# The first expert slots in another order: multiplication, gelu, cast, and the wait for the second layer's weights

**Profiler page.** How to read it: one execution, slowest core, us unless ns; L and a number is a source line. 1 busy time by engine, 2 the same in 40 slices (tenths; PEclk the granted TensorE clock), 3 DMA queues, 4 the chain that set the end, 5 groups by cost and what they waited for, 6 DMA issues and landing times. The chain is left out here.

```text
span 374.7 us, 9279 instructions
## 1 busy us (share of the span) xinstructions
PE 351.1 (94%) x2523; PEld 303.8 (81%) x2523; DVE 322.0 (86%) x632; ACT 275.7 (74%) x758; POOL 207.5 (55%) x231
## 2 busy tenths in 40 slices
PE   7999788799989999999899899989999999999986
PEld 2788434399989999999899799989889778788875
DVE  3997689858999999999789979997985799999665
ACT  3887945557687878787777867877885887777861
POOL 3899000653233357666676758877787438884210
PEclk9999899969999999999999999999999999999999
DMA  6832937544344455545545564556452102220001
GB/s 192 223 113 57 373 126 211 153 123 136 108 140 106 150 148 149 151 140 150 152 143 149 148 170 137 157 153 151 130 147 75 42 0 58 56 60 28 30 28 58
DMA packets 45521, 47.01 MB, mean 125 GB/s; under 512 B 6928, under 2 KB 33712, under 8 KB 45216
## 3 DMA queue, kind: packets, MB, share of 16 engines
q1 hardware_dynamic: 40288, 36.88, 32.9%
q0 software_dynamic: 4320, 8.86, 9.8%
q10 hardware_dynamic: 864, 0.69, 0.7%
HBM read 32.89 MB, written 13.50 MB: 124 GB/s over the span
## 5 line engine op out<-in xcount | busy, mean ns | idle before, releaser
L467 POOL DMA_INDIRECT xg<-xn_rows,slot_tok x71 | 71.3, 1004 | 98.3 <-PE banks L523 56.3
L562 ACT ACTIVATE xT<-banks,b1T 128x128 f32<-128x128 f32 x284 | 81.6, 375 | 23.3 <-PE banks L533 23.3
L484 POOL DMA_INDIRECT qk_exp<-expert_rows,ranki x64 | 78.3, 1224 | 19.1 <-issue 19.1
L545 PE MATMUL banks<-w_sb,xT 128*128 x568 | 80.6, 285 | 0.0
L533 PE MATMUL banks<-xgT,w 128*128 128x128 f32 x568 | 76.6, 279 | 0.0
L545 PEld LDWEIGHTS banks<-w_sb,xT 128*128 128x128 f32 x568 | 70.1, 194 | 1.3 <-issue 0.2
L533 PEld LDWEIGHTS banks<-xgT,w 128*128 128x128 f32 x568 | 70.6, 195 | 0.0
L679 DVE TENSOR_TENSOR cq<-banks,phi 128x360 f32<-128x360 f32 (+1 forms) x96 | 47.4, 548 | 17.4 <-PE banks L668 17.4
L651 DVE TENSOR_TENSOR low<-outer,high 128x1152 fp32r<-128x1152 f32 x32 | 43.5, 1360 | 6.2 <-ACT high L645 6.1
L688 DVE TENSOR_REDUCE sums<-cq 128x144 f32<-128x1152 f32 x32 | 42.9, 1342 | 0.1
L645 ACT CAST high<-outer 128x1152 fp32r<-128x1152 f32 x32 | 36.9, 1154 | 4.9 <-DVE outer L634 3.1
(11 more groups left out here) (206 smaller groups left out, 707.1 us busy)
## 6 DMA issues: line engine op xcount, KB each, us to landing
w<-in_L_ffn_W SPq DMA_DIRECT2D x71, 256.0 KB
expert_rows<-ye SPq DMA_DIRECT2D x71, 64.0 KB, 1.6
expert_rows<-x_sb SPq DMA_DIRECT2D x2, 2048.0 KB, 9.9
x_sb<-in_L_attn_x SPq DMA_DIRECT2D x8, 256.0 KB, 4.4
xn_rows<-xn SPq DMA_DIRECT2D x8, 256.0 KB, 2.4
w_sb<-in_L_ffn_W SPq DMA_DIRECT2D x8, 256.0 KB, 4.0
out<-outer SPq DMA_DIRECT2D x7, 256.0 KB, 2.2
xg<-xn_rows,slot_tok POOLq DMA_INDIRECT x71
```

Source lines behind the costliest of these rows:

```text
L467: pool.indirect_dma_start(out=xg[n][:, :], out_offset=None, in_=xn_dram, in_offset=bass.IndirectOffsetOnAxis(ap=slot_tok[:, j:j + 1], axis ...
L484: pool.indirect_dma_start(out=y_moe[:, i, k, :], out_offset=None, in_=y_dram, in_offset=bass.IndirectOffsetOnAxis(ap=ranki[:, 0, k, i:i + ...
L545: last = nc.tensor.matmul(y, hidT[p][:, c, :], w2_sb[:, ds(e * NC + c, 1), :], start=False, stop=(c == NC - 1))
L562: last = nc.scalar.activation(hidT[p][:, c, :], ps[3 + p][:, c * P:(c + 1) * P], ACT.Gelu_apprx_tanh, bias=b1T[:, ds(e * NC + c, 1)])
```

**Old kernel.**

| what | value |
|---|---|
| time, median of 3 runs (lowest to highest) | 376.78 us (374.49 to 376.91) |
| span of the profiled execution | 374.7 us |
| mean granted TensorE clock of it | 0.986 |
| TensorE matmuls busy | 351.1 us (94%) |
| VectorE busy | 322.0 us (86%) |
| ScalarE busy | 275.7 us (74%) |
| GpSimd busy | 207.5 us (55%) |

**Task.**

```python
xn = _layernorm(x)
x = x + L0_attn(xn) + L0_ffn(xn)          # both read xn
# L0_attn: K_sum += k_t;  KV += k_t v_t;  y_t = (q_t KV) / max(q_t K_sum, EPS)
# L0_ffn:  the two best experts e of 8 for each token
h = gelu(xn @ W1[e] + b1[e])              # 128 -> 512
y = h @ W2[e] + b2[e]                     # 512 -> 128
```

**Change tried.** In the first step that has anything to multiply, TensorE multiplies slot 0 before it transposes slot 1. ScalarE casts the first high half in the `between` of step -1, behind the gelu of slot 0, and the second in the `between` of step 0, behind the gelu of slot 1. TensorE waits for W2 and the bias rows in the first `down` instead of ahead of all steps. All later steps keep their order.

```diff
@@ def down(pe, base, s, e):
         pe.wait_ge(gelu_ready, j + 1)
         if from_(j, 1):
             pe.wait_ge(ye_ready, j)
+        else:
+            pe.wait_ge(w2_in, 16 * NE)
+            pe.wait_ge(bias_rows, 16 * 6)
@@ def expert_tensor(pe, base, s, expert, between=None, batch=None):
+        if base + s == -1:
+            up(pe, base, s + 1)
         if some(base, s + 2):
             xg_transpose(pe, base, s + 2)
         if batch is not None:
             attn_transpose(pe, batch)
-        if some(base, s + 1):
+        if some(base, s + 1) and base + s != -1:
             up(pe, base, s + 1)
@@ def steps(...):
-    def steps(eng, expert_step, even, odd, first=None, second=None, last=None):
+    def steps(eng, expert_step, even, odd, first=None, second=None, third=None, last=None):
...
             if j == SUMS_AT[0] - 2:
                 between = second
+            elif j == SUMS_AT[0] - 1:
+                between = third
@@ ScalarE
                 attn_tokens(act, 0)
                 attn_keys(act, 0, 0, 0)
                 attn_keys(act, 0, 1, 0)
+
+            def second():
                 attn_high(act, 0, 0, 0)
 
-            def second():
+            def third():
                 attn_high(act, 0, 1, 0)
...
-                  first=first, second=second, last=last)
+                  first=first, second=second, third=third, last=last)
@@ TensorE, ahead of the steps
             pe.wait_ge(late_in, 16 * 2)
-            pe.wait_ge(w2_in, 16 * NE)
-            pe.wait_ge(bias_rows, 16 * 6)
             pe.wait_ge(idx_ready, 2)
```

**Estimate beforehand.** TensorE was taken to bound the expert steps, busy 108.37 of 111 us. 376.78 - 1.05 = 375.7 us with the low clock stretch, 376.78 - 2.5 = 374.3 us without; likeliest 375.5 us, range 373.4 to 377.3 us.

**Effect.** The edit hardly moved the run time (-0.43%).

| what | before | after |
|---|---|---|
| time, median of 17 runs each | 375.9 us | 373.71 us (373.07 to 376.22) |
| ratio of the times, 95% interval | | 0.9957 [0.9938, 0.9975] |
| span of the profiled execution | 374.7 us | 373.2 us |
| mean granted TensorE clock of it | 0.986 | 0.991 |
| TensorE matmuls busy | 351.1 us | 350.3 us |

The kernel is faster by 0.43% (0.25 to 0.62%), about 1.6 us; the two medians differ by 2.2 us. Ratios leave out runs over 1.5% above the fastest of their kernel (one before time of 399.03 us here; among the experiments, six of the 30 before times and one with the multiplication alone), while the medians are of all runs.

The account below looks back on a forecast made before the run.

Parts of the forecast that it names:

- The copy can start where the cast did, 1.05 us are removed: Ahead of the third transposition: the second transposition's copy starts at 73.63 us, the cast's old place, taking 1.05 us off the path.
- The earlier multiplication adds nothing: First slot: the first multiplication moves ahead some 0.8 us, but ScalarE reaches its gelu at 73.9 us anyway; nothing added.
- The wait for W2 gets nothing: Start of the expert steps: the weights' wait moves to where they have long landed; given no gain.
- The later second high half hides: Second slot: the high half ends later behind a gelu, but its sum is needed some 6 us later; should hide.
- the way to slower: Later high halves leave VectorE behind, fourth and fifth slots wait, the clock stays low a few us longer: 378.3 us.
- The clock stays low as before, or it is kept (4 chances in 10): TensorE's half-speed stretch until 80.7 us: stays, 375.7 us, or full clock is kept, 374.3 us, 4 chances in 10.
- the path term: Alternating ScalarE and TensorE path before the steady run: 1.05 us removed by starting the copy where the cast did.
- the clock term: Low stretch until 80.7 us: full clock saves at most 2.8 us, about 1.5 us let through; 4 chances in 10.

**Why the prediction was right in the time, and where its steps missed.**

The change made the kernel faster by 1.6 us (ratio 0.9957, interval 0.9938 to 0.9975; 373.71 us). The main cause shown is ScalarE's order: the 1.15 us cast of the first high half no longer stands ahead of the copy that the third transposition waits for. With the two casts moved alone the ratio was 0.9923 (0.9886 to 0.9960); with the multiplication alone it was 0.9978 (0.9950 to 1.0007) and with the wait for W2 alone 1.0008 (0.9978 to 1.0039). Between the first and the third transposition there were 4.14 to 4.17 us in all four profiled kernels with the cast in front and 3.08 to 3.13 us in all four with the cast behind the gelu, 1.05 us less. This order gives time in two ways: the path to the attention's first sum is shorter, and TensorE's clock is low for less time.

The second way shows in the clock of every run. The table gives the number of runs at each mean granted clock and their mean span in us. Before are two series of runs of the kernel before that have a clock on record, 24 and 23 of them; filled means that matmuls on zeros stand in TensorE's idle gaps.

| mean clock | before, 47 runs | casts alone, 7 | after, 17 | before filled, 12 | after filled, 12 |
|---|---|---|---|---|---|
| 0.998 to 1.000 | 2, 370.9 | 1, 369.6 | 0 | 2, 370.8 | 1, 369.6 |
| 0.994 to 0.995 | 5, 371.9 | 4, 371.3 | 11, 371.7 | 7, 372.6 | 7, 371.5 |
| 0.989 to 0.991 | 21, 373.5 | 1, 372.6 | 5, 373.2 | 3, 374.2 | 4, 372.9 |
| 0.985 to 0.986 | 19, 374.9 | 1, 374.2 | 1, 374.4 | 0 | 0 |

A clock of 0.994 or more was granted in 7 of 47 runs before, in 11 of 17 after and in 5 of 7 with the casts alone, but only in 2 of 11 with the multiplication alone and in 2 of 12 with the wait alone. The low time, twice (1 - mean clock) times the span, was 7.9 us on average in the 47 runs before and 5.1 us in the 17 after. In the profiles 6.8 us of it cost 2.4 us at the first sum; at that price, an estimate, 2.8 us less low time is worth 1.0 us, more than half of the measured 1.6 us.

At an equal clock the kernel after is 0.2 to 0.5 us shorter than before, the casts alone 0.7 to 1.3 us, and the filled new order 1.1 to 1.3 us shorter than the filled old one. These differences hold the path's part, but not exactly: the two series of before differ by up to 0.4 us at an equal clock, the runs measured beside the kernel after have no clock on record, and the table does not tell where in a run the clock was low. That the place counts is seen at 0.994 to 0.995, where the filled old order is 0.6 us longer than the unfilled one. How the 1.6 us divide between path and clock is therefore an estimate.

- *The copy can start where the cast did, 1.05 us are removed.* Right at the third transposition, to the hundredth (4.16 to 3.11 us). But the forecast carried all of it to the end, and there that step was too large. At full clock the attention's first sum came 7.39 us behind the first transposition in the old order with TensorE's gaps filled, and 6.52 to 6.71 us in the new one: 0.7 to 0.9 us. Part of the rest went at the fourth transposition, which at full clock followed the third by 2.24 us in the old order and by 2.55 us with the casts alone, with 0.25 us idle for gathered rows.
- *The earlier multiplication adds nothing.* Right up to the third transposition: with it alone, the third transposition stayed at 4.16 us and TensorE's idle time in front of it grew to 2.18 us. The ratio of 0.9978 (0.9950 to 1.0007) leaves a small gain possible, and beside moved casts the sum came 0.2 us sooner with it, in one pair of executions.
- *The wait for W2 gets nothing.* Right: alone it gave 1.0008 (0.9978 to 1.0039), and the first transposition waited for gathered rows.
- *The later second high half hides, and the way to slower is that it doesn't.* Right, and the slower way did not come: behind the first sum there are 294.0 us in the profile before and 293.7 to 294.2 us in all the others. Its room is used up, though: VectorE idled 3.67 us ahead of the first product with the sums before, and not at all after, where the product follows the subtraction directly (timelines of VectorE, the first row of the kernel before, the others of the kernel after):

```profile
82.07 1.49 DVE L679 TENSOR_TENSOR cq<-banks,phi 128x360 f32<-128x360 f32 x3 [3.67 <-PE banks L668]
...
79.03 1.36 DVE L656 TENSOR_TENSOR low<-outer,high 128x1152 fp32r<-128x1152 f32 x1 [1.23 <-ACT high L650]
80.35 1.49 DVE L684 TENSOR_TENSOR cq<-banks,phi 128x360 f32<-128x360 f32 x3
```

- *The clock stays low as before, or it is kept (4 chances in 10).* This step failed: it had two outcomes, and the profile after showed a third, a low stretch of 3.4 us instead of 6.8 us. The old order has all three lengths too: 6.8 us in the kernel before, 3.4 us with the wait alone moved, none with the multiplication alone moved. The price was mis-sized as well. The forecast let 1.5 of 2.8 us through to the end; the full stretch cost 2.4 us at the first sum (9.81 against 7.39 us with the gaps filled), since the subtraction was done in time, at 78.4 us, and TensorE alone was late with the sum, at 80.72 us (timeline of the kernel before, VectorE):

```profile
77.04 1.36 DVE L651 TENSOR_TENSOR low<-outer,high 128x1152 fp32r<-128x1152 f32 x1 [0.88 <-ACT high L645]
```

So the forecast gain of 1.3 us came near the measured 1.6 us partly by luck: the path term was somewhat too large, and the clock term too small in its price and in how often it would pay. The forecast time of 375.5 us is 1.8 us above the measured 373.71 us, and about half of that is its base, the median 376.78 us of 3 runs where 17 runs gave 375.9 us.

In the two profiles the first sum came 2.18 us sooner behind the first transposition. Against the wait moved alone, whose low stretch is 3.4 us too, it came 1.25 us sooner (8.88 and 7.63 us); the shorter low stretch is the other 0.93 us. Of the 1.25 us only 0.87 us are the path at full clock (7.39 and 6.52 us, both with gaps filled); the rest is that a low stretch of 3.4 us, beginning at another place in each, cost 1.49 us in the old order and 1.11 us in the new one. The clocks above show a shorter low time on average; that it comes from the shorter idle stretch ahead of the third transposition is argued, not shown. Filling the gaps took the old order to 0.9944 (0.9916 to 0.9972) of the kernel before and the new order to 0.9946 (0.9924 to 0.9968), so for the new order the fillers added little to the 0.9957 that it has without them.

**What to carry to other kernels.**

Where a pipeline starts, look at the in-order engine that feeds the others and put the short copy that somebody waits for ahead of the long operation that nobody needs yet; price it by the distance between two marks behind and ahead of the edit, not by spans, since a start can be early or late for other reasons. With the steady stretch behind bound by one engine, time won ahead of it arrived in full here: the tail was the same within 0.5 us in eight profiles. If TensorE's clock falls in a start of small gaps, sort the runs by their mean granted clock before reading a gain out of two medians, and compare profiles only at low stretches of equal length and place, or with the gaps filled: part of a gain can be the clock.

**What the runs showed that was not expected.**

The clock falls at places in the head that the change doesn't touch, and not in every execution. The windows of 40 to 50 us in the kernel before:

```profile
40.00:50.00 10.00, 7.07 (x48) 4.11 (x46) 5.70 (x21) 8.40 (x9) 0.00 (x0) 0.83 0.91 385
```

and in the kernel with only the casts moved:

```profile
40.00:50.00 10.00, 6.80 (x53) 3.87 (x52) 7.17 (x26) 9.73 (x11) 0.00 (x0) 1.00 0.91 385
```

The code of the two kernels is the same there, yet the second stayed at full clock and reached the first transposition at 69.07 us, not at 70.91 us; with only the multiplication moved it was the same (1.00, 69.45 us). The kernel after with its gaps filled met a further fall between 5 and 15 us (mean clock 0.83, against 1.00) and started at 72.56 us. The first transposition thus moved by up to 3.5 us between executions, more than twice what the change is worth, and 23 runs of one kernel, the one before, spread from 373.35 to 377.07 us. The Trainium skill, "TensorE: Matmul & The Clock Gate", section "What's actually happening", says that the clock has only two levels and that the number of slow matmuls at a start varies between runs of one kernel. The traces agree: within a stretch the granted clock is 1.00 or 0.50, and its low time between 70 and 83 us was 6.8, 3.4 or 0 us in kernels with the old ScalarE order.

A held clock at this place is cheap to have: seven matmuls on zeros (1.67 us) in a gap that ScalarE leaves, with six more ahead, gave the kernel before 0.56% (0.28 to 0.84%).
